# An attention and mixture-of-experts block on one core: from one loop that does both to three stages with x kept in SBUF

## The edit

x stays in SBUF (X) from the router to the end, and the attention and the expert results are added to it there; the output is stored once, a segment at a time. The normalised rows go to HBM. The program has three stages. The first does the router, and from its sixth step on also ten of the sixteen segments of attention, one a step. The lists of tokens are written by indirect DMAs of one word per token (64 of them, one for each column of 128 tokens), and one indirect DMA reads them back. The second stage does all 48 pairs of expert tiles, with weights taken from HBM and results stored by plain DMAs in the order of the lists. The third does the other six segments of attention, while 64 indirect DMAs gather the expert results of the tokens. The scores of a segment are made twice: once with queries in the partitions for the maximum, which is then taken off the queries by an added row, and once with keys in the partitions for the exponential, so that probabilities need no transposing. Causal masks enter PSUM by matmuls with an identity. The sums of the softmax come from matmuls with columns of ones.

```diff
-SLOTS = 3
-NPAIR = NSEG * SLOTS
...
+NTILE = 96
+NPAIR = NTILE // 2
...
+UX = 6
+RG = 6
+RW = 4
+RY = 3
+UY = 4
...
+FIRST = 4
+NFIRST = 10
...
+        X = sb("X", [P, NSEG, R, D])
...
+        S = [ctx.enter_context(nc.psum_tensor(f"S{g}", [P, 512], FP32)) for g in range(4)]
...
+        TICK_OF = {FIRST + 1 + t: t for t in range(NFIRST)}
+        LAST = NSEG + 1
...
+            sp.wait_ge(pk_done, 1)
+            for n in range(NPAIR):
+                if n % 2 == 0:
+                    word = sp.value_load(pk[0:1, n // 2:n // 2 + 1], min_val=0, max_val=2 ** 20 - 1)
+                u = n % RW
+                if n >= RW:
+                    sp.wait_ge(y_psum, n - RW + 1)
+                for t in range(2):
+                    e = (word >> (5 * (n % 2 * 2 + t))) & (E - 1)
+                    sp.dma_start(w1n[:, u, t, :], w1[bass.ds(e, 1)].rearrange("a p n -> (a p) n"))\
+                        .then_inc(w_in_now[u], 16)
+                    sp.dma_start(w2n[t * HID:(t + 1) * HID, u, :], w2[bass.ds(e, 1)].rearrange("a p n -> (a p) n"))\
+                        .then_inc(w_in_now[u], 16)
...
+            def spread(s):
+                pool.wait_ge(mv_done, s + 1)
+                if s >= 2:
+                    pool.wait_ge(nb_done, s - 1)
+                pool.tensor_tensor(sd[:, :], mv[:, s % 2, :, 1], eps[:, :], ALU.add).then_inc(sd_done, 1)
+                pool.wait_ge(sd_done, s + 1)
+                pool.tensor_tensor(rs[:, s % 2, :], sd[:, :], power[:, :], ALU.pow).then_inc(rs_done, 1)
...
+            def places(s):
+                for r in range(R):
+                    n = s * R + r
+                    pool.indirect_dma_start(out=listed[:, :],
+                                            out_offset=bass.IndirectOffsetOnAxis(ap=sidx[:, n:n + 1], axis=0),
+                                            in_=cst[:, K_TOK + n:K_TOK + n + 1], in_offset=None).then_inc(id_out, 16)
...
+            pool.indirect_dma_start(out=ids[:, :], out_offset=None, in_=listed_tile[:, :],
+                                    in_offset=bass.IndirectOffsetOnAxis(ap=at[:, 0:1], axis=0)).then_inc(ids_in, 16)
...
+            for n in range(NPAIR):
+                u = n % RG
+                if n >= RG:
+                    pool.wait_ge(tr2_psum, n - RG + 1)
+                for t in range(2):
+                    m = 2 * n + t
+                    pool.indirect_dma_start(out=xg[:, u, t, :], out_offset=None, in_=rows[:, :],
+                                            in_offset=bass.IndirectOffsetOnAxis(ap=gidx[:, m:m + 1], axis=0))\
+                        .then_inc(xg_in[u], 16)
...
+            for s in range(NSEG):
+                u = s % UY
+                if s >= UY:
+                    pool.wait_ge(comb_done, s - UY + 1)
+                for r in range(R):
+                    n = s * R + r
+                    pool.indirect_dma_start(out=yg[:, u, r, :], out_offset=None, in_=ys[:, :],
+                                            in_offset=bass.IndirectOffsetOnAxis(ap=ypos[:, n:n + 1], axis=0))\
+                        .then_inc(yg_in[u], 16)
...
+            def stats(s):
+                dve.wait_ge(x_in[s], 16)
+                for r in range(R):
+                    last = dve.bn_stats(st[:, s % 2, r, :], X[:, s, r, :])
+                last.then_inc(st_done, 1)
+            def moments(s):
+                if s >= 2:
+                    dve.wait_ge(xn_done, s - 1)
+                dve.wait_ge(st_done, s + 1)
+                for r in range(R):
+                    last = dve.bn_aggr(mv[:, s % 2, r, :], st[:, s % 2, r, :])
+                last.then_inc(mv_done, 1)
+            def scales(s):
+                dve.wait_ge(mv_done, s + 1)
+                dve.wait_ge(rs_done, s + 1)
+                dve.scalar_tensor_tensor(nb[:, s % 2, :], mv[:, s % 2, :, 0], -1.0, rs[:, s % 2, :],
+                                         ALU.mult, ALU.mult).then_inc(nb_done, 1)
...
+            def maxima(i):
+                dve.wait_ge(s_psum, i + 1)
+                if i:
+                    dve.wait_ge(mT_psum, i)
+                for g in range(4):
+                    last = dve.reduce_max(mtz[:, :, 2 * DH * g:2 * DH * (g + 1):DH],
+                                          S[g][:, :].rearrange("p (c m k) -> p c m k", c=C, m=2), AX.X)
+                last.then_inc(max_done, 1)
+            def less_max(i):
+                dve.wait_ge(mT_psum, i + 1)
+                dve.wait_ge(qk_done, i + 1)
+                for m in range(2):
+                    last = dve.scalar_tensor_tensor(qm[:, i % 2, :, m, :],
+                                                    QK[:, 0:D].rearrange("p (c n) -> p c n", c=C),
+                                                    cst[:, K_ROW + m:K_ROW + m + 1], qm[:, i % 2, :, m, :],
+                                                    ALU.mult, ALU.add)
+                last.then_inc(qm_done, 1)
+            def normed(i):
+                dve.wait_ge(o_psum, i + 1)
+                dve.reciprocal(rec[:, :], PV[:, D:2 * D]).then_inc(rec_done, 1)
+                dve.wait_ge(rec_done, i + 1)
+                if i:
+                    dve.wait_ge(r_psum, i)
+                dve.tensor_tensor(oT[:, :, :].rearrange("p c n -> p (c n)"), PV[:, 0:D], rec[:, :], ALU.mult)\
+                    .then_inc(oT_done, 1)
...
+            for s in range(STEPS):
+                t = TICK_OF.get(s)
+                if t is not None:
+                    less_max(t)
+                if s + 1 < NSEG:
+                    stats(s + 1)
+                if s % 2 and 0 <= (s - 3) // 2 < NG:
+                    placed((s - 3) // 2)
+                if t is not None and t >= 1:
+                    normed(t - 1)
+                if s + 1 < NSEG:
+                    moments(s + 1)
+                    scales(s + 1)
+                if s % 2 == 0 and 0 <= (s - 2) // 2 < NG:
+                    largest((s - 2) // 2)
+                    ranked((s - 2) // 2)
+                    chosen((s - 2) // 2)
+                if t is not None and t >= 1:
+                    added(t - 1)
+                if s == FIRST:
+                    values(0)
+                    maxima(0)
+                if t is not None:
+                    values(t + 1)
+                    maxima(t + 1)
+            tables()
...
+            for t in range(NFIRST, LAST):
+                if t < NSEG:
+                    less_max(t)
+                normed(t - 1)
+                if t == LAST - 1:
+                    for s in COMB[t]:
+                        combine(s)
+                added(t - 1)
+                if t + 1 < NSEG:
+                    values(t + 1)
+                if t != LAST - 1:
+                    for s in COMB[t]:
+                        combine(s)
+                if t + 1 < NSEG:
+                    maxima(t + 1)
...
+            def normalise(s, half):
+                act.wait_ge(nb_done, s + 1)
+                if half == 0 and s >= UX:
+                    act.wait_ge(t_psum, 2 * (s - UX) + 2)
+                    act.wait_ge(rows_out[s % UX], 16 * (s // UX))
+                for r in (2 * half, 2 * half + 1):
+                    last = act.activation(xn[:, s % UX, r, :], X[:, s, r, :], ACT.Identity,
+                                          scale=rs[:, s % 2, r:r + 1], bias=nb[:, s % 2, r:r + 1])
+                if half == 1:
+                    last.then_inc(xn_done, 1)
...
+            def queries_keys(i):
+                act.wait_ge(qk_psum, i + 1)
+                if i >= 2:
+                    act.wait_ge(st_psum, i - 1)
+                for c in range(C):
+                    for m in range(2):
+                        act.activation(km[:, i % 2, c, m, :], QK[:, c * P:(c + 1) * P], ACT.Identity,
+                                       scale=cst[:, K_HEAD + m:K_HEAD + m + 1], bias=kbias[:, c, m:m + 1])
+                for c in range(C):
+                    for m in range(2):
+                        last = act.activation(qm[:, i % 2, c, m, :], QK[:, D + c * P:D + (c + 1) * P], ACT.Identity,
+                                              scale=qscale[:, m:m + 1], bias=qbias[:, c, m:m + 1])
+                last.then_inc(qk_done, 1)
+            def exps(i):
+                act.wait_ge(st_psum, i + 1)
+                if i:
+                    act.wait_ge(o_psum, i)
+                for g in range(4):
+                    last = act.activation(PT[:, g, :, :, :].rearrange("p c m k -> p (c m k)"), S[g][:, :], ACT.Exp)
...
+            for s in range(STEPS):
+                t = TICK_OF.get(s)
+                if s < NSEG:
+                    turned(s, 0)
+                if s + 1 < NSEG:
+                    normalise(s + 1, 0)
+                if s < NSEG:
+                    turned(s, 1)
+                if s == FIRST:
+                    queries_keys(0)
+                if t is not None:
+                    queries_keys(t + 1)
+                if s + 1 < NSEG:
+                    normalise(s + 1, 1)
```

(301 more changed lines are left out.)

1227 lines of the change are left out of this document (474 added, 753 removed).

## What the kernel has to compute

```python
xi = xr[:, :, OFFSET::R, :]
scores = jnp.einsum('bsqhd,bskhd->bshqk', q, k) / jnp.sqrt(jnp.asarray(dh, xi.dtype))
scores = jnp.where(causal, scores, jnp.asarray(-1000000000.0, xi.dtype))
p = jax.nn.softmax(scores, axis=-1)
...
logits = x_flat @ router_w.T + router_b
routed_idx = jnp.argmax(logits, axis=-1)
h = jax.nn.relu(x_flat @ w1 + b1)
return jax.nn.relu(h @ w2 + b2)
...
x = x + attn(xn) + ffn(xn)
```

## Where the time went without the edit

| | us |
|---|---|
| time, median of three | 460.84 |
| the profiled execution: its time | 459.65 |
| the profiled execution: its span | 457.5 |
| first gather of expert rows starts | 125.65 |
| PE busy | 315.6 (69% of the span) |
| DVE busy | 296.7 (65%) |
| POOL busy | 268.2 (59%) |
| ACT busy | 232.2 (51%) |
| the final DMA of the attention, 1,920 KB, issue to landing | 14.5 |
| the final DMA of the last segment, 128 KB, issue to landing | 9.5 |

### Its profile

How to read it: one execution, slowest core, us unless ns; L and a number is a source line. 1 busy time by engine, 2 the same in 40 slices (tenths; PEclk the granted TensorE clock), 3 DMA queues, 4 the chain that set the end, 5 groups by cost and what they waited for, 6 DMA issues and landing times.

```text
span 457.5 us, 10307 instructions
## 1 busy us (share of the span) xinstructions
PE 315.6 (69%) x2678; PEld 239.6 (52%) x2678; DVE 296.7 (65%) x1079; ACT 232.2 (51%) x803; POOL 268.2 (59%) x409
## 2 busy tenths in 40 slices
PE   0596661524367877779769797797887978679650
PEld 0464440412245665657547676586665766557430
DVE  5368968889754376666767758667576684766710
ACT  3677870023271365664746737556476463755710
POOL 6365640076455667666667666676666676666520
PEclk9958976555557989989998898988988989999955
DMA  7899979011023354443534444444454345433066
GB/s 239 298 323 289 317 259 235 16 30 53 0 69 107 96 137 116 123 129 100 150 107 116 141 114 127 136 119 134 121 141 125 106 131 120 112 82 81 14 88 95
DMA packets 47099, 60.59 MB, mean 132 GB/s; under 512 B 8382, under 2 KB 39464, under 8 KB 46893
## 3 DMA queue, kind: packets, MB, share of 16 engines
q1 hardware_dynamic: 35790, 37.24, 26.2%
q0 software_dynamic: 11296, 23.20, 20.8%
HBM read 26.65 MB, written 23.13 MB: 109 GB/s over the span
## 4 chain that ended last, share of the span: by engine, by line
POOL 25%; issue 24%; DMA 18%; PE 13%; DVE 10%; ACT 2%; SPq 2%; POOLq 2%; DVEq 0%; ACTq 0%
POOL xin L434 13%; POOL out L464 8%; DMA xin<-rows,gcol 6%; DMA rows<-xin 6%; DMA xa<-xTa 3%; DMA xin<-in_x 3%; PE bank L1002 3%; PE bank L992 2%; PE bank L1050 2%; ACT count L858 2%; PE bank L1085 2%; DVE at_slot L625 1%; PE bank L981 1%; PE bank L1034 1%; POOL scol L454 1%
## 5 line engine op out<-in xcount | busy, mean ns | idle before, releaser
L464 POOL DMA_INDIRECT out<-yb,scol x96 | 97.0, 1010 | 72.8 <-issue 59.6
L434 POOL DMA_INDIRECT xin<-rows,gcol x96 | 95.2, 991 | 29.8 <-issue 28.9
L858 ACT ACTIVATE count<-count,nmax 128x128 f32<-128x128 f32 x256 | 98.8, 388 | 9.0 <-DVE nmax L711 8.8
L1085 PE MATMUL bank<-ident,count 128*128 128x128 f32 x256 | 48.7, 322 | 37.6 <-ACT count L858 37.0
L649 DVE TENSOR_SCALAR xT<-xin 128x256 f32<-128x256 f32 x96 | 38.4, 441 | 54.4 <-DMA xin<-rows,gcol 54.3
L711 DVE CUSTOM_DVE_ANT_0 count<-bank,causal 128x128 f32<-128x128 f32 x256 | 56.8, 286 | 16.5 <-PE bank L1077 16.3
L1085 PEld LDWEIGHTS bank<-ident,count 128*128 128x128 f32 x256 | 34.1, 161 | 48.0 <-ACT count L858 42.9
L832 ACT ACTIVATE xT<-bank 128x512 f32<-128x512 f32 x48 | 28.7, 597 | 56.3 <-PE bank L981 47.8
L1002 PE MATMUL bank<-w_now,hT 65*128 65x256 f32 x192 | 53.1, 401 | 1.6 <-DVE hT L677 1.6
L858 ACT ACTIVATION_READ_ACCUMULATOR count<-count,nmax 128x1 f32 x256 | 47.9, 187 | 0.0
L839 ACT ACTIVATE hT<-bank,w_now 64x128 f32<-64x128 f32 x64 | 23.3, 364 | 42.1 <-PE bank L992 38.4
(11 more groups left out here) (120 smaller groups left out, 536.9 us busy)
## 6 DMA issues: line engine op xcount, KB each, us to landing
rows<-xin SPq DMA_DIRECT2D x16, 516.0 KB, 4.6
xin<-in_x SPq DMA_DIRECT2D x16, 512.0 KB, 5.0
w_now<-w_s SPq DMA_DIRECT2D x96, 65.3 KB
w_now<-w_s SPq DMA_DIRECT2D x96, 64.0 KB
w_s<-in_w SPq DMA_DIRECT2D x1, 2088.1 KB
w_s<-in_w SPq DMA_DIRECT2D x1, 2048.0 KB
xa<-xTa SPq DMA_DIRECT2D x16, 128.0 KB
out<-att POOLq DMA_DIRECT2D x1, 1920.0 KB, 14.5
```

The source lines that it names most:

```text
L434: pool.indirect_dma_start(out=xg[:, s, t, :], out_offset=None, in_=rows[:, :], in_offset=bass.IndirectOffsetOnAxis(ap=gcol[:, s, t:t + 1], ...
L464: pool.indirect_dma_start(out=out_rows[:, :], out_offset=bass.IndirectOffsetOnAxis(ap=scol[:, s, t:t + 1], axis=0), in_=yb[:, s, t, :], in ...
L858: last = act.activation(probs[:, 4 * j + m, :], probs[:, 4 * j + m, :], ACT.Exp, scale=-1.0, bias=nmax[:, 4 * j + m:4 * j + m + 1], accum_ ...
L1085: last = pe.transpose(bank[j][:, m * P:(m + 1) * P], probs[:, 4 * j + m, :], ident[:, :])
```

## Measured

New time over old: 1.344, so slower.

The kernel after takes 620.68 us (median of four runs, 614.55 to 631.33), against 460.63 us before: a ratio of 1.344 (95% interval 1.333 to 1.355). The direction of the forecast was right, the time lies 72.7 us above the upper end of its range. The ratio leaves out one disturbed run. The profiled execution took 614.55 us, with a span of 612.3 us.

What follows compares the result with a forecast made beforehand. The prediction took GpSimd's queue to pace the old loop and a chain across in-order engines the new first stage. Terms of 50, 200, 30, 150 and 92 us made about 520, shaded to 512 us, range 462 to 548.

Steps and rivals of the forecast that it cites:

- The loop before is paced by GpSimd: Loop of the kernel before: four indirect DMAs per pair of tiles, each 0.99 us and about 0.3 us of issue, bound 48 pairs.
- Expert tiles no longer hide behind attention, nor attention behind them: Kernel after: the change takes apart what ran together, so expert tiles lose their cover, and 64 more gathers come behind them.
- One step is a chain across in-order engines, some 20 us: First stage: one step of router and attention passes between waiting engines, some 20 us; ten steps take 200 us.
- The sum: One mixed step of the first stage: 6 + 8 + 2 + 3 us and handoffs, some 20 us.
- 50 us until the first such step: Start of the first stage: 50 us pass before the first step of router and attention together.
- 150 us for the experts, with GpSimd's floor at 125: Second stage: expert tiles take 150 us, of which 125 is GpSimd's floor for 96 gathers at 1.3 us.
- The other two terms: 30 us for last router steps, lists and tables; 92 us for the third stage, whose 64 gathers are 83 us.
- The five terms: Whole kernel after: 50 us start, 200 mixed steps, 30 last router steps, lists and tables, 150 experts, 92 third stage.
- The strongest way to the other side: Normalising runs ahead of attention, a step costs about 13 us, experts stay at GpSimd's floor; ends near 435 us; faster: 0.13.

## Looking back

### Why the prediction was right in direction and wrong in size

**The main cause.** The kernel got slower because attention, which the kernel before hid entirely, now lies open. With all attention left out the kernel before takes 459.0 us instead of about 461 (ratio 0.997, 0.993 to 1.001), and the kernel after 455.3 instead of 620.7. So attention costs nothing that can be told from noise before, and 165 us after (the 455.3 is one execution). The rest of the rewrite (x kept in SBUF, lists by indirect writes, weights from HBM, results gathered at the end) is not where the time went: without attention the two kernels take about the same. Of the loss, 155.8 us lie before the first expert tile: it starts at 342.2 us with ten segments of attention in the first stage and at 186.4 without any. The six segments of the third stage lengthen it only from 90.6 to 98.5 us, since 64 gathers on GpSimd fill it anyway.

**"The loop before is paced by GpSimd": right.** Its four indirect DMAs make a pair of tiles take 6.24 us with the attention taken out too, and the time does not move. The granted clock of that run was 0.559 of full speed, near the lower of TensorE's two levels, against 0.829 with attention, and even that cost nothing.

**"Expert tiles no longer hide behind attention, nor attention behind them": right, and it is the whole loss.** A router step alone takes 9.1 us in the run without attention. In the third stage, with no router beside it, a segment takes 14.1 to 16.1 us from maxima to maxima, 15.2 on average (526.79 to 587.50 us in the trace, four segments). 9.1 + 15.2 = 24.3, and the mixed step takes 24.2 on average: mixing the two hides next to nothing. With nine of the ten segments moved into the third stage the first stage got 132.1 us shorter, the third 123.2 longer, and the time came to 606.7 us, not clearly different from 620.7.

**"One step is a chain across in-order engines, some 20 us": the mechanism holds, the size failed.** It measured 24.2, which makes 242 us instead of 200 and is the largest single miss. The chain ran as described: in one step ScalarE stood idle for 11.99 us until VectorE and GpSimd had the next segment's scale, while queries and keys waited in PSUM. With most of the router's calls put behind those of attention (all but the logits on TensorE and ScalarE, and with the maxima still last on VectorE), and nothing else changed, the step fell to 20.4 us and the time to 583.9, so the order in the queues is part of the cost; how much an order with no router work ahead would give is open. The Trainium skill, "TensorE: Matmul & The Clock Gate", in its section on the array's architectural detail, says that ScalarE's and VectorE's queues are strictly first in, first out. The trace agrees: ScalarE had keys ready at 166.98 us and took them at 174.43, after the normalisation ahead of them.

The sum was 6 us for VectorE with its wait for GpSimd, 8 for ScalarE, 2 for a set of scores and 3 for the maxima, 19 and handoffs. In one step, from the end of the maxima at 162.23 us to that of the next at 186.82, the same four took 10.7, 7.3, 4.0 and 2.5, in all 24.5. (Two of the times behind the 8, 0.55 us for normalising 128x256 values and 0.31 for queries and keys, are lower than the rows of the kernel before have them, 0.592 and 0.363; that did not make the miss, as ScalarE's part came out under 8.)

Four things in the step were left out of the sum or put too low:

- VectorE's part was put at 6 us. From the end of the maxima (162.23) to the scale of the next segment (172.92) it took 10.7 in that step, 3.00 of them waiting for TensorE's ranks, which come behind attention and new queries in TensorE's order. Two more steps of the routing (0.42 each) follow that wait. In every second step there are no ranks to wait for: in the next one the same part took 6.8 (186.82 to 193.61).
- The reciprocal of the sums of the softmax took 1.75 us. Before, it acted on 16 elements per partition; now it acts on 256, as the sums come out of the matmul already spread over the channels. I had not priced it. A reciprocal of the kernel before took 0.24.
- A set of scores was put at 2 us. In that step it took 3.95 (180.39 to 184.34): TensorE had been idle for 7.36 us, and the granted clock from 180.3 to 184.3 was 0.50, the level of 1.2 GHz. In the next step, after a pause of 0.34 us and at a granted clock of 1.00 (2.4 GHz), the set took 2.2.
- Only one set of scores was in the sum. In that next step, of 23.4 us, the other set is in the chain too, as it comes behind the router's logits in TensorE's order: TensorE stood for 7.85 us until ScalarE had the logits, and the set took 3.4 (199.89 to 203.28).

The clocks of the third point, in the table by stretch of the kernel after:

```profile
180.30:184.30 4.00, 3.91 (x40) 2.33 (x44) 0.00 (x0) 0.00 (x0) 0.00 (x0) 0.50 0.04 13
...
205.50:207.80 2.30, 2.23 (x38) 1.47 (x38) 0.61 (x3) 0.00 (x0) 0.00 (x0) 1.00 0.00 0
```

**"50 us until the first such step": 67.0.** GpSimd splits the biases into three parts between the powers of the first two segments, and later does four list writes ahead of a power. The chain of waits of the kernel after shows both, some 5 us each (19.52 to 24.59 and 47.33 to 52.34); where the other 7 lie is not shown:

```profile
18.47 1.05 POOL rs L388
19.52 0.36 POOL b_h L364
...
24.93 1.03 POOL rs L388
...
47.33 1.20 POOL listed L394
...
52.64 1.06 POOL rs L388
```

**"150 us for the experts, with GpSimd's floor at 125": 171.6.** Here the pace came from elsewhere. GpSimd was busy for 91.5 us of the stage, the DMA engines 81% of it; in the chain of waits of that stretch the loads of expert weights from HBM have 25.3%, and their issue on SyncE 22.3% more. The floor was right as a floor and was not what bound. That the weights did is read from this chain; no run changed them alone.

**The other two terms held.** From the last mixed step to the first gather 33.0 us against 30; the third stage 98.5 against 92. The five terms add up to 522 forecast and 612.3 measured: 42 of the difference in the mixed steps, 22 in the experts, 17 in the start. Shading the sum down to 512, for overlap that the chain gave no reason for, added 8 to the miss.

**The strongest way to the other side** was that normalising runs ahead of attention at 13 us a step. The queues as written do not let it: ScalarE's next normalising waits for a scale that comes behind attention's work in VectorE's order. With most of the router's work moved behind attention a step still took 20.4 us. An order with no router work ahead of attention was not tried, so whether one comes near 13 is open.

### What to carry to other kernels

Before two kinds of work that shared a loop are put into stages of their own, leave one of them out of the old kernel and time it: what costs nothing there can cost its full latency alone, here about 15 us a segment, unless the stage that gets it has another bound to hide it, as the six segments beside the late gathers, which added 8 us together. Fewer instructions and less busy time on VectorE (75 us less) did not help, as no engine was the limit in the slow stage. Calls from two chains interleaved in in-order queues added up their waits here; to estimate such a step, add both chains, and count each wait of one engine on another's place in its order.

### What was unexpected of the hardware

- A reciprocal of 128x256 values from PSUM took 1.75 us on VectorE, four times the 0.42 of a product of the same shape. The Trainium skill, "VectorE: DVE Perf Modes", in its section on the fixed hardware budget, says that the reciprocal is done by iterative divide operations with a repeat count of eight. The trace agrees in so far as the reciprocal took longer than the product; it shows no count.
- An indirect DMA that writes one 4-byte word for each of 128 partitions held GpSimd for 0.980 us, one that gathers 128 rows of 1 KB for 0.954: the bytes made no difference to it. Whether the number of rows does is not shown, as all had 128.
